# Where ScalarE makes the second half's decay among its work of a scan step

**Profiler page.** One profiled execution on the slowest core, in us unless ns is written; L12 is line 12 of the kernel. 1 busy time (PEld: TensorE's weight loads), 2 busy tenths in 40 slices (PEclk: granted clock), 3 DMA queues, 4 the chain that ended last, 5 costly groups with the idle time before them and its releaser, 6 DMA issues. The chain is left out here.

```text
span 2616.3 us, 41617 instructions
## 1 busy us (share of the span) xinstructions
PE 2155.8 (82%) x12906; PEld 1596.8 (61%) x12906; DVE 1882.6 (72%) x2557; ACT 1946.2 (74%) x3638; POOL 1971.9 (75%) x1394
## 2 busy tenths in 40 slices
PE   3777667988889888889888888888888898788994
PEld 1555545666666666567666566666665666667763
DVE  2999987778777787787877787777777778775211
ACT  4888766887787878888778878778778877776342
POOL 2999889777978778886878768787788868795312
PEclk8889787998999989989899889999889988999897
DMA  4444435656566656566556655665566665665662
GB/s 144 154 156 167 133 131 198 199 190 187 186 208 204 186 190 193 183 209 190 183 188 205 186 186 176 211 205 180 188 202 192 198 189 176 200 199 175 199 199 70
DMA packets 325644, 478.42 MB, mean 183 GB/s; under 512 B 32024, under 2 KB 207408, under 8 KB 325424
## 3 DMA queue, kind: packets, MB, share of 16 engines
q1 hardware_dynamic: 317232, 458.97, 55.2%
q0 software_dynamic: 8192, 16.79, 2.0%
HBM read 445.82 MB, written 29.83 MB: 182 GB/s over the span
## 5 line engine op out<-in xcount | busy, mean ns | idle before, releaser
L1085 POOL TENSOR_TENSOR state<-state,rows_bc 128x1024 f32<-128x1024 f32 x512 | 1204.6, 2359 | 171.2 <-DVE last L1265 148.8
L654 PE MATMUL y_acc<-ident,state 128*128 128x128 f32 x4096 | 589.9, 291 | 187.5 <-POOL state L1085 187.4
L654 PEld LDWEIGHTS y_acc<-ident,state 128*128 128x128 f32 x4096 | 499.8, 151 | 240.0 <-POOL state L1085 219.0
L1257 DVE TENSOR_TENSOR_SCAN state<-decay,last,drive 128x512 f32<-128x512 f32 x400 | 501.0, 1274 | 103.1 <-ACT decay L841 39.9
L1257 DVE TENSOR_TENSOR_SCAN state<-decay,drive 128x512 f32<-128x512 f32 x400 | 477.3, 1215 | 72.1 <-ACT decay L841 55.8
L1074 POOL TENSOR_TENSOR drive<-dtu,rows_bc 128x512 f32<-128x512 f32 x288 | 367.6, 1277 | 95.5 <-DMA rows_bc<-bc_rows 92.6
L793 PE MATMUL scratch<-xsT,w 128*128 128x128 f32 x2704 | 413.4, 299 | 0.0
L793 PEld LDWEIGHTS scratch<-xsT,w 128*128 128x128 f32 x2704 | 347.0, 201 | 92.7 <-issue 92.7
L829 ACT ACTIVATE decay<-dt,a_neg 128x512 f32<-128x512 f32 x512 | 361.9, 713 | 18.0 <-POOL dt L1092 17.4
L1234 DVE TENSOR_TENSOR drive<-dtu,rows_bc 128x512 f32<-128x512 f32 x512 | 349.2, 682 | 4.4 <-DMA rows_bc<-bc_rows 1.4
L1279 DVE TENSOR_TENSOR hg<-scratch,g_act 128x512 f32<-128x512 f32 x184 | 125.6, 683 | 242.0 <-PE scratch L793 226.3
(11 more groups left out here) (153 smaller groups left out, 2992.7 us busy)
## 6 DMA issues: line engine op xcount, KB each, us to landing
rows_bc<-bc_rows SPq DMA_DIRECT2D x512, 512.0 KB, 4.3
w<-in_W SPq DMA_DIRECT2D x522, 256.0 KB
xs<-x_sorted SPq DMA_DIRECT2D x184, 64.0 KB, 3.9
y_sorted<-ys SPq DMA_DIRECT2D x88, 128.0 KB, 3.7
rows_bc<-in_W SPq DMA_DIRECT2D x30, 256.0 KB
xn<-in_x SPq DMA_DIRECT2D x8, 512.0 KB, 6.8
res<-in_x SPq DMA_DIRECT2D x8, 512.0 KB, 6.3
out<-x SPq DMA_DIRECT2D x8, 512.0 KB, 5.2
```

Of the source, the lines that this page charges most:

```text
L654: mm = pe.matmul(y_acc[:, i, h * P:(h + 1) * P], state[:, k % 4, h, i * P:(i + 1) * P], ident[:], start=False, stop=(n == N - 1), is_trans ...
L1085: pool.tensor_tensor(state[:, k % 4], state[:, k % 4], rows_bc[:, row(q, k), 1:2, :].to_broadcast([P, NH, CH]), ALU.mult).then_inc(product ...
L1257: dve.tensor_tensor_scan(state[:, k % 4, h, :], decay, drive, last[:, n, h:h + 1] if s % NC else 0.0, ALU.mult, ALU.add).then_inc(scan_rea ...
```

**Timings so far.**

| | before |
|---|---|
| median of 3 runs | 2621.19 us |
| profiled execution, time | 2617.99 us |
| profiled execution, span | 2616.3 us |
| mean granted TensorE clock | 0.899 |
| TensorE busy (matmul) | 2155.8 us, 82% |
| VectorE busy | 1882.6 us, 72% |
| ScalarE busy | 1946.2 us, 74% |
| GpSimd busy | 1971.9 us, 75% |

**Computes.**

```python
dA = jnp.exp(dt[..., None] * A)                       # the decays
dBu = dt[..., None] * Bm[:, :, None, :] * u[..., None]  # the drives
def step(h, ins):
    dA_t, dBu_t, C_t = ins
    h = dA_t * h + dBu_t
    y = jnp.einsum('bdn,bn->bd', h, C_t)
    return (h, y)
...
x = _layernorm(x + mamba(forward) + mamba(backward))
x = _layernorm(x + experts(x))
```

**Patch.** One line of the list of step k. Where step k+1 is plain, `decay1` of step k+1 used to stand behind `decay0` and the evacs, except in step 7 of each segment, where it stood first. It now stands first in all of them.

```diff
     decays = [("decay0", *at(k + 2))] + evacs
     if (k + 1) % N in PLAIN:
-        decays.insert(0 if local == SESSION + 1 else len(decays), ("decay1", *at(k + 1)))
+        decays.insert(0, ("decay1", *at(k + 1)))
     events = [("row_load", *at(k + 3))]
```

**Outcome.** The kernel now needs 0.76% more time.

| | before | after |
|---|---|---|
| median, 6 runs each | 2614.57 us | 2637.32 us |
| ratio after / before | | 1.0076, 95% interval 1.0057 to 1.0095 |
| profiled execution, time; span | 2617.99; 2616.3 us | 2634.79; 2633.1 us |
| mean granted TensorE clock | 0.899 | 0.898 |

The kernel became slower by 0.76%, about 20 us. The prediction had said 2600 us.

A forecast was written before the change was run, and what follows sets the result against it. No engine alone was taken to bound the steps, each three quarters to four fifths busy; waits handing from engine to engine set their length. 2621 - 38 + 16 = 2599 us, predicted as 2600 us, range 2555 to 2643.

The forecast's parts named there:

- With the decay first the wait goes, and most of the 95.7 us with it: VectorE's scans in 59 places: most of their 95.7 us standing for the second half's plain decay was expected to go.
- About 40% of it reaches the end, 38 us: Of VectorE's 95.7 us, about 40% (38 us) shortens the run; VectorE then meets a turned drive, DRAM row or GpSimd.
- Late copies in steps 0 and 1 cost 16 us: ScalarE's copies stand behind a decay awaiting that step's scan; mostly slack, 0.5 us in each of 32 segments, 16 us.
- The strongest way to the other side: Late copies in steps 0 and 1 stall TensorE 2 us per segment, 64 us; 40 us return: 2645 us. No separate chance.
- model case of a gain: ScalarE stood 1.14 us for an expert tile before making the decay; the scan's 2.37 us wait for it would go.

**Why the prediction was wrong.**

**The outcome as a whole.** The prediction had VectorE spared 38 us and TensorE delayed by 16 us, 2600 us in sum. The kernel became 0.76% (20 us) slower instead. Its 2637.32 us still lie inside the stated range of 2555 to 2643 us, but that is the width of the range: the direction was wrong, and so were both terms. The main cause is one that the sum doesn't have: in one step in 64, step 11 of a sequence, the decay now overtakes the copies on which the router's logits hang, and that costs 9 to 13 of the 20 us.

**"With the decay first the wait goes, and most of the 95.7 us with it": half of it went.** VectorE's wait for the second half's decay fell from 95.7 to 45.7 us. The other half was there to be seen ahead of time: 45.2 us of the 95.7 stood in step 8 of the segments, whose decay is made in step 7, and in step 7 it stood first already. What it waits for is not the copies but the table loads and the Silu of the step before, as in the kernel after:

```profile
1299.73 1.28 ACT L821 ACT_TABLE_LOAD   x1
...
1301.02 0.69 ACT L841 ACTIVATE decay<-dt,a_neg 128x512 f32<-128x512 f32 x1
...
1301.82 1.28 DVE L1257 TENSOR_TENSOR_SCAN state<-decay,last,drive 128x512 f32<-128x512 f32 x1 [1.57 <-ACT decay L841]
```

A total over the whole span was priced without asking in which steps the diff acts.

The Trainium skill ("Perfetto Trace Analysis", the section on the Tensor Engine instruction) calls ScalarE and VectorE strictly first in, first out. The traces agree: before the change a decay whose inputs were there stood behind the copy of a tile that wasn't, and in the router's step of the seventh sequence the scan waited 3.63 us for it; after it the copies stood behind the decay.

**"About 40% of it reaches the end, 38 us": none did.** With the decay first in all plain steps except steps 0 and 1 of the segments and the router's step 11, the kernel took 1.0002 times the kernel before (0.9983 to 1.0021). VectorE's 27.0 us less for the decay came back as 22.0 us more for the expert tiles of TensorE and 7.7 us more for its y sums. 40% of 27.0 us would have been 11 us, and the interval leaves 4 us at most. The prediction had said that VectorE would meet its next wait, but it named a turned drive, a row from DRAM and GpSimd, and priced them at 60%; the waits that grew were those for TensorE's tiles and sums, and by as much as had been spared. TensorE's own stands for GpSimd's products fell from 187.4 to 172.7 us there, and the kernel was no faster for that either.

**"Late copies in steps 0 and 1 cost 16 us": sized too high.** With the decay first in these steps only the kernel took 1.0016 times the kernel before (1.0000 to 1.0033), 4 us with 9 us at most; putting them back in the changed kernel gave 0.24% (1.0076 to 1.0052), 6 us. A copy some microseconds late was indeed mostly slack. The strongest way to the other side that the prediction named was this one, at 64 us; the outcome was on that side, but not for that reason.

**The term that was missing, and the main cause: step 11 of a sequence, the router's.** The change puts the decay ahead of two copies there: that of `dt`, from which the next segment's decays are made, and that of `x1T`, from which TensorE makes the router's logits. Putting back this one step in the changed kernel gave 12 us of the 20 (1.0076 to 1.0030); with steps 0 and 1 put back already, it gave 13 us (1.0052 to 1.0002); and moving the decay first in this step alone cost 0.33% (0.10 to 0.56), 9 us. With the decay there ahead of the expert tile's copy alone, and behind those of `dt` and `x1T`, the kernel was level (0.9998, 0.9975 to 1.0021). The `x1T` copies end 0.4 to 2.0 us later, counted from the end of step 10's scan. That alone costs little: the two changed sequences in which the clock came back after 3.4 us took 18.4 and 18.7 us from step 10 to step 13, against 18.5 and 17.7 us for the same sequences before. Most of the time is lost where TensorE's lower clock lasts. In the seventh sequence it lasted 13.7 us without a break after the change, against two stretches of 3.4 us before, and the logits product took 3.58 instead of 1.95 us. In the fifth and sixth sequences of the changed kernel the copies came equally late; the one with 13.7 us of the lower clock took 21.3 us over steps 11 to 13, the one with two stretches of 3.4 us took 18.4 us. Over seven sequences these steps took 146.8 us against 133.1 before, and 9.5 of these 13.7 us lie in the three in which the low stretch became a long one. VectorE's wait for the logits went from 34.0 to 62.9 us, far more than the 17.6 us of waits for the decay that it was spared in step 12. The prediction had priced this very stretch as its model case of a gain, the 2.37 us for which the scan of step 12 of the fifth sequence had waited, without looking at what VectorE meets next in the same stretch: a wait of 3.73 us for the logits, which no earlier scan shortens and a later copy lengthens.

The pieces are nothing from the waits removed, 4 to 7 us in steps 0 and 1, and 9 to 13 us in the router's step: 13 to 20 us, against 20 us measured. Each piece has an interval of 4 to 7 us either way, so they agree with the whole but don't split it finely.

**What stays open.** That the lower clock goes with most of the loss in the router's steps is shown, and so is that it lasts more often with the decay first: in the third to seventh sequences in 8 of 15 cases, against none of 20 with the decay behind all the copies. What makes it last is open. The longer stand of TensorE for the `dt` copy doesn't explain it: after stands of 0.7 us the low stretch was long five times and short five times. With the decay moved behind the `dt` and `x1T` copies, so that they don't wait for it, three of seven sequences still had a long stretch of it (one of seven before, five with the decay first), and the kernel was level. The clock itself was not taken as a variable in any run. The Trainium skill ("TensorE: Matmul & The Clock Gate", the section on the HAM clock gate) says that the phase of the clock gate isn't set by the kernel's start and that one kernel's count of slow matmuls differs from run to run. The kernel with only step 11 changed ranged from 2618.13 to 2645.12 us, which would fit, but no run here shows the phase.

**What to carry to other kernels.**

On an engine that works in order, making one result earlier makes all that it overtakes later: before moving it, list the consumer of each overtaken copy and ask which engine stands for it. Split a total of waits by the place in which it occurs, and drop what the diff doesn't touch, before it enters a sum. And a wait is only worth what is left after the next wait of the same engine: if VectorE, freed from the decay, meets a tile of TensorE or the logits, the microseconds only change their name.

**What the runs showed of the hardware.**

How long TensorE ran at its lower clock in the router's steps depended on where one 0.68 us instruction of ScalarE stood. In the third to seventh sequences the low stretch was 13.7 us in 8 of 15 cases with this instruction first, and never as long in 20 cases with it behind the copies (one execution of each kernel).

In the seventh sequence of the kernel after, the clock was 0.50 in three windows of 3.4 us in a row in which TensorE was recorded busy for 3.23, 3.40 and 3.40 us; it did not rise within them. What TensorE did just before doesn't tell a long stretch from a short one: with the decay first, after a stand of 0.7 us the low stretch was 13.7 us five times and 3.4 us five times, and after one of 2.1 us it was 13.7 us three times and 3.4 us twice.

With the copies at the same time, 13.7 us of the lower clock instead of two stretches of 3.4 us went with steps 11 to 13 of a sequence that were 2.9 us longer (21.3 against 18.4 us).
